# Splitting VectorE's rounding instructions of a quantisation over three steps of an attention loop

### Which function is being tuned?

```python
def _nearest_on_grid(x, grid):
    idx = jnp.clip(jnp.searchsorted(grid, x), 0, grid.shape[0] - 1)
    idx_lo = jnp.maximum(idx - 1, 0)
    v_hi = grid[idx]
    v_lo = grid[idx_lo]
    return jnp.where(jnp.abs(x - v_lo) <= jnp.abs(x - v_hi), v_lo, v_hi)

def _mx_quantize(t, eps=1e-30):
    rows, K = t.shape
    blocks = t.reshape(rows, K // BLOCK_SIZE, BLOCK_SIZE)
    scales = jnp.maximum(jnp.max(jnp.abs(blocks), axis=-1) / FP6_E2M3_MAX, eps)
    q = _nearest_on_grid(blocks / scales[..., None], _GRID)
    return (q, scales)
...
xq, xs = _mx_quantize(x2)
wq, ws = _mx_quantize(w2)
xd = (xq * xs[..., None]).reshape(x2.shape)
wd = (wq * ws[..., None]).reshape(w2.shape)
out = xd @ wd.T + bias
...
x = x + _layernorm(_L0_attn_ref(_layernorm(x, axis=-1), ...), axis=-1)
x = x + _layernorm(_L0_ffn_ref(_layernorm(x, axis=-1), L0_ffn_weight, L0_ffn_bias), axis=-1)
```

### Which lines change?

The three instructions of `quantise_round` and the two of `quantise_ties` and of `quantise_end` are dealt out anew; none is added or removed. The first (shift) goes to step 4 ahead of the split of the turned x, the second (round) stays behind it, the third (subtract) moves to step 5 with the two of the ties, and the last two move from the end of step 5 to step 6, behind the low part of q. In the tail their order is as before.

```diff
+            def quantise_shift(width):
+
+                gx, gs, gh = (g[:, 0:width] for g in (g_x, g_s, g_h))
+                stepped(dve.scalar_tensor_tensor(gs, gh, 1.5 * 2 ** 24, gx, ALU.mult, ALU.add))
+                settle()
+
             def quantise_round(width):
 
+                gs, gh, gy = (g[:, 0:width] for g in (g_s, g_h, g_y))
+                stepped(dve.scalar_tensor_tensor(gy, gh, -1.5 * 2 ** 24, gs, ALU.mult, ALU.add))
+                settle()
+
+            def quantise_ties(width):
+
                 gx, gs, gh, gy = (g[:, 0:width] for g in (g_x, g_s, g_h, g_y))
-
-                stepped(dve.scalar_tensor_tensor(gs, gh, 1.5 * 2 ** 24, gx, ALU.mult, ALU.add))
-                settle()
-                stepped(dve.scalar_tensor_tensor(gy, gh, -1.5 * 2 ** 24, gs, ALU.mult, ALU.add))
-                settle()
                 stepped(dve.tensor_tensor(gs, gy, gx, ALU.subtract))
                 settle()
-
-            def quantise_ties(width):
-
-                gx, gs, gh, gy = (g[:, 0:width] for g in (g_x, g_s, g_h, g_y))
                 stepped(dve.tensor_tensor(gs, gs, gh, ALU.is_equal))
...
                 for u in STEPS:
+                    width = 128 if c.first else N
                     if c.behind(u - 2):
                         finish_heads(c, u - 2)
                     if c.ahead(u + 1):
                         split_q(c, u + 1)
+                    if u == 6:
+                        quantise_end(width, wd_ready if c.first else xd_ready)
                     if c.ahead(group_of(u)[1]):
                         reduce_squares(c, u)
...
-                    width = 128 if c.first else N
                     if u == 4:
                         quantise_step(width)
+                        quantise_shift(width)
                     if u == 5:
                         quantise_ties(width)
-                        quantise_end(width, wd_ready if c.first else xd_ready)
...
                 quantise_step(N)
+                quantise_shift(N)
                 quantise_round(N)
```

More of the change, by code:

```diff
@@ L1287, in quantise_step, with quantise_round @@
                 settle()
-            def quantise_round(width):
-                gx, gs, gh, gy = (g[:, 0:width] for g in (g_x, g_s, g_h, g_y))
+            def quantise_shift(width):
+                gx, gs, gh = (g[:, 0:width] for g in (g_x, g_s, g_h))
                 stepped(dve.scalar_tensor_tensor(gs, gh, 1.5 * 2 ** 24, gx, ALU.mult, ALU.add))
                 settle()
+            def quantise_round(width):
+                gs, gh, gy = (g[:, 0:width] for g in (g_s, g_h, g_y))
                 stepped(dve.scalar_tensor_tensor(gy, gh, -1.5 * 2 ** 24, gs, ALU.mult, ALU.add))
-                settle()
-                stepped(dve.tensor_tensor(gs, gy, gx, ALU.subtract))
                 settle()
@@ L1302, in quantise_ties @@
                 gx, gs, gh, gy = (g[:, 0:width] for g in (g_x, g_s, g_h, g_y))
+                stepped(dve.tensor_tensor(gs, gy, gx, ALU.subtract))
+                settle()
                 stepped(dve.tensor_tensor(gs, gs, gh, ALU.is_equal))
```

### What did one profiled run look like?

One profiled execution on the slowest core, in us unless ns is written; L12 is line 12 of the kernel. 1 busy time (PEld: TensorE's weight loads), 2 busy tenths in 40 slices (PEclk: granted clock), 3 DMA queues, 4 the chain that ended last, 5 costly groups with the idle time before them and its releaser, 6 DMA issues.

```text
span 773.1 us, 20004 instructions
## 1 busy us (share of the span) xinstructions
PE 722.6 (93%) x6538; PEld 535.7 (69%) x6538; DVE 532.3 (69%) x1054; ACT 462.2 (60%) x805; POOL 450.9 (58%) x1173
## 2 busy tenths in 40 slices
PE   4699999999999999999999999999999999999883
PEld 3476767876777777876668767777777767787563
DVE  6746655688658875688666886488756886468537
ACT  4546766466646766577664767467665676647510
POOL 4136665467645675567654675466755676646840
PEclk9779999999999999999999999999999999999996
DMA  6500000000100001000010000000010000100010
GB/s 151 103 3 2 3 2 15 1 3 1 29 14 0 1 0 42 0 0 1 1 42 0 1 0 28 14 0 1 0 42 0 0 0 0 29 2 2 1 28 15
DMA packets 16239, 11.19 MB, mean 14 GB/s; under 512 B 1563, under 2 KB 15403, under 8 KB 16093
## 3 DMA queue, kind: packets, MB, share of 16 engines
q1 hardware_dynamic: 15534, 8.80, 4.5%
q0 software_dynamic: 640, 1.69, 1.0%
HBM read 8.32 MB, written 2.16 MB: 14 GB/s over the span
## 4 chain that ended last, share of the span: by engine, by line
PE 80%; DVE 9%; ACT 5%; issue 3%; POOL 2%; DMA 0%; DVEq 0%; SPq 0%; ACTq 0%; POOLq 0%
PE ps_scores L865 20%; PE ps_heads L884 16%; PE ps_work L913 10%; PE ps_work L928 7%; PE ps_work L811 6%; PE ps_work L813 5%; PE ps_work L812 5%; PE ps_work L896 5%; PE ps_work L894 2%; DVE qn L1241 1%; DVE q_lo L1259 1%; ACT k_hi L658 1%; PE ps_work L950 1%; POOL probs L524 1%; POOL added L538 1%
## 5 line engine op out<-in xcount | busy, mean ns | idle before, releaser
L524 POOL TENSOR_SCALAR_AFFINE_SELECT probs<-probs 128x128 f32<-128x128 f32 (+1 forms) x512 | 132.8, 297 | 248.3 <-ACT probs L620 240.4
L620 ACT ACTIVATE probs<-ps_scores 128x1024 f32<-128x1024 f32 (+2 forms) x192 | 170.2, 887 | 81.5 <-PE ps_scores L865 80.9
L548 POOL TENSOR_TENSOR added<-added,probs 128x258 f32<-128x258 f32 (+2 forms) x384 | 165.3, 437 | 20.3 <-issue 0.2
L884 PE MATMUL ps_heads<-probs,v_sb 128*64 128x512 f32 (+4 forms) x1280 | 156.9, 389 | 0.9 <-POOL probs L524 0.9
L884 PEld LDWEIGHTS ps_heads<-probs,v_sb 128*64 128x64 f32 x1280 | 82.0, 136 | 81.3 <-issue 69.9
L538 POOL TENSOR_TENSOR added<-probs 128x386 f32<-128x386 f32 x128 | 115.5, 924 | 0.0
L865 PE MATMUL ps_scores<-q_hi,k_hi 64*128 64x512 f32 (+4 forms) x640 | 104.8, 322 | 0.0
L643 ACT ACTIVATE r_s<-ps_work 128x512 f32<-128x512 f32 x64 | 38.3, 599 | 110.4 <-PE ps_work L896 110.3
L865 PE MATMUL ps_scores<-q_lo,k_hi 64*128 64x512 f32 (+4 forms) x640 | 94.4, 289 | 0.0
L865 PE MATMUL ps_scores<-q_hi,k_lo 64*128 64x512 f32 (+4 forms) x640 | 94.0, 288 | 0.0
L1224 DVE TENSOR_REDUCE ss<-sq 128x16 f32<-128x1024 f32 x64 | 77.8, 1216 | 22.2 <-ACT sq L632 21.7
(11 more groups left out here) (175 smaller groups left out, 1402.9 us busy)
## 6 DMA issues: line engine op xcount, KB each, us to landing
x_in<-in_L_attn_x_dram SPq DMA_DIRECT2D x8, 256.0 KB, 2.8
x<-in_L_attn_x_dram SPq DMA_DIRECT2D x8, 256.0 KB, 3.0
out_dram<-g_s SPq DMA_DIRECT2D x7, 256.0 KB, 2.4
heads<-in_L_attn_Wkv_dram SPq DMA_DIRECT2D x2, 512.0 KB, 5.6
k_rows<-in_krows_dram POOLq DMA_DIRECT2D x2, 493.9 KB, 12.3
heads<-in_L_attn_Wq_dram SPq DMA_DIRECT2D x1, 512.0 KB, 7.7
wout_sb<-in_L_attn_Wout_dram SPq DMA_DIRECT2D x1, 512.0 KB, 15.0
k_rows<-in_krows_dram POOLq DMA_DIRECT2D x2, 164.6 KB, 6.4
```

Source lines behind the costliest of these rows:

```text
L524: last = pool.affine_select(out=tk, in_=tk, compare_op=ALU.is_ge, fill=0.0, base=0, pattern=[[1, width]], channel_multiplier=-1)
L548: pool.tensor_tensor(a[:, at:], a[:, at:], p[:, PCOL[kt]:PCOL[kt] + QN[kt]], ALU.add) \
L620: act.activation(probs_sb[v % 2][:, :, p0:p0 + CW[j]], ps_scores[:, k % 4:k % 4 + 2, 0:CW[j]], ACT.Exp) \
L884: mm = pe.matmul(ps_heads[HALF[half], Q0[kt]:], v_sb[:, kt, h0:h0 + DH], probs[u % 2][half][:, PCOL[kt]:PCOL[kt] + QN[kt]], start=(kt == 0 ...
```

### What were the times without the change?

| | |
|---|---|
| median of 3 runs | 776.0 us (771.01 to 777.56) |
| profiled execution | 774.71 us, span 773.1 us |
| TensorE matmul busy | 722.6 us (93%) |
| VectorE busy | 532.3 us (69%) |
| ScalarE busy | 462.2 us (60%) |
| GpSimd busy | 450.9 us (58%) |
| chain that ended last | TensorE 80%, VectorE 9%, ScalarE 5%, issue 3%, GpSimd 2% |

### Did it help?

Run time stayed within half a per cent, down by 0.48%.

| | before | after |
|---|---|---|
| median of 20 runs | 774.99 us (770.86 to 777.56) | 770.54 us (768.01 to 774.27) |
| ratio after/before | | 0.9952, 95% interval 0.9937 to 0.9968 |
| profiled execution | 774.71 us, span 773.1 us | 773.69 us, span 772.1 us |
| turn of xd to turn of xd, mean of five | 89.88 us | 89.48 us |

The kernel is 0.5% faster. The two profiled spans must not be set against each other directly: TensorE's mean granted clock between 25 and 65 us was 0.81 in the execution before and 0.74 in the one after, and the first turn of quantised data began at 104.20 and 105.89 us. The period of the loop, from one turn of xd in step 6 to the next, lies behind that stretch; over five periods it comes from the starts 192.62 and 642.03 us before, 193.99 and 641.38 us after.

A forecast was written before the change was run, and what follows sets the result against it. TensorE was taken to bound the kernel (93% busy). A net 0.7 to 0.8 us in each of seven sequences gave 5 to 6 us, hence 770.5 us, range 766.5 to 776.0.

The forecast's parts named there:

- 7 x 1.18 = 8.3 us at most: Step 5: TensorE's 1.18 us wait for the low part of q goes in each of seven sequences, 8.3 us at most.
- the shift was to be free: Step 4: the shift fills VectorE's 0.58 us wait for the turned x's high part, delaying the split little over 0.1 us.
- 1.18 - 0.2 - 0.3: Net gain per sequence: the step 5 wait less allowances for GpSimd and a later turn of xd, 0.7 to 0.8 us.
- a later turn of xd: Step 6: the last two instructions stand ahead of qn's reduction, so qn and the turn of xd come 0 to 0.6 us later.
- a shorter step 5 in exchange: Step 5's tail becomes shorter by about 1.2 us because the last two instructions move to step 6.
- GpSimd as the next limit: Step 5: GpSimd's masks and sums may become the next limit and keep 0.1 to 0.3 us of each sequence's gain.

### Why was the prediction right in its direction and too high in its gain?

**The main cause.** The kernel became faster because TensorE no longer waits 1.18 us in step 5 of each of the six sequences of the loop for the low part of q, without which it cannot turn k. VectorE has two instructions fewer to do ahead of it there: the shift (the first of the rounding), now ahead of the split that makes the low part of the turned x, and the subtract (the third), now behind the normalised k. TensorE's total wait for the low part of q fell from 13.6 to 5.7 us; in the last body the wait of step 5 fell from 1.26 to 0.53 us only. With the subtract alone taken from that place (the shift put back behind the split) the wait was 0.47 us, with both taken it was gone, and with neither (only the last two instructions of the quantisation moved from step 5 to step 6) it was 1.19 us and the kernel was no faster: 776.28 us, ratio 1.0017 (0.9986 to 1.0047).

**What was right.** The prediction named this wait, put it at 7 x 1.18 = 8.3 us at most, for the six sequences of the loop and the last body, and the lists of waits show 7.9 us gone. It forecast 770.5 us; the median was 770.54 us. That agreement is luck in part: it counted down from 776.0 us, the median of three runs, and the median of 20 was 774.99 us. It forecast a gain of 0.7% (770.5/776.0 = 0.993), and 0.5% was measured (ratio 0.9952, 0.9937 to 0.9968).

**The step that failed: the shift was to be free.** The prediction let the shift fill the 0.58 us in which VectorE waits for the high part of the turned x, and delay its split by little over 0.1 us, at no price. It summed 1.18 - 0.2 - 0.3, or 0.7 to 0.8 us of gain a sequence, where 0.2 us stood for GpSimd and 0.3 us for a later turn of xd; the period fell by 1.18 - 0.25 - 0.53 = 0.40 us, from 89.88 to 89.48 us. Of the two waits that were left, the 0.25 us are the shift's own. The split came 0.40 us behind the end of ScalarE's instruction (355.57 us, split at 355.97 us), against 0.03 us before, and TensorE waited 0.25 us for it. The change makes VectorE wait for the shift's completion ahead of the split, which does not need its result; the chain of waits shows the shift's end at 355.77 us, then two entries of VectorE's sequencer, and only then the split:

```profile
355.06 0.70 DVE g_s L1292
355.77 0.03 issue
355.80 0.04 DVEq L1073
355.84 0.05 issue
355.88 0.04 DVEq L1204
355.92 0.04 issue
355.97 0.70 DVE xlnT_lo L1205
```

With that wait moved to the round, the next instruction that needs the result, the 0.25 us were gone and the kernel took 763.21 us in four executions, ratio to the kernel before 0.9872 (0.9816 to 0.9927).

**The turn of xd.** TensorE turns the quantised data (xd) in step 6, once VectorE has normalised q there (qn). The prediction let qn come 0 to 0.6 us later, with 0.3 us as its middle; TensorE's wait there grew by 0.53 us (0.23 to 0.76 us), so 3.1 us in six sequences. It took two things together, the shift with its completion wait in step 4 and the last two instructions in step 6: with the completion wait moved to the round, with the shift put back behind the split, or with the last two put back in step 5, the wait was 0.23 us as before, and with only the last two moved it was 0.32 us. So the last two in step 6 did not cause it by their plain length.

What links the two is read from one profile against another, as no run altered GpSimd. Compared with the kernel whose completion wait was moved, and counted from the turn of x in step 4, VectorE's subtract in step 5 came 0.31 us later, while GpSimd's masks began at the same place. GpSimd ended two masks in 0.54 us in place of 0.99 us and began its additions 0.45 us earlier, and VectorE's next instruction, the comparison, now fell inside them: it took 1.25 us in place of 0.69 us. The last two then began inside the next additions and took 1.02 + 0.84 us in place of 0.68 + 0.69 us. That is about 1.05 us in all. About half of it was taken up by idle time that VectorE had in the other kernel, of which 0.33 us stood ahead of the low part of k; the rest is the 0.53 us.

The Trainium skill, "SBUF — State Buffer", section "Who interferes with whom", says that a VectorE instruction with two inputs in SBUF contends with a GpSimd instruction that reads SBUF and that the order of issue decides which one blocks. For the additions the trace agrees, with 1.25 us for a comparison begun inside them and 0.69 us for one begun 0.09 us ahead of them. For the masks it is less plain: the last two, begun inside a row of six masks, kept their 0.68 and 0.69 us, and it was the masks that became longer. Whether the loser stands still for the whole of the other's instruction is not shown here.

**Moving the last two.** The prediction took the move of the last two instructions from step 5 to step 6 into its sum as a price, with a shorter step 5 in exchange. It gave nothing: with them put back at the end of step 5 the low part of q in step 6 came only 0.19 us late, the turn of xd waited 0.23 us, and the period was 89.09 us against 89.48 us. In whole executions the two cannot be told apart (ratio 0.9942, 0.9918 to 0.9966, against 0.9952, 0.9937 to 0.9968). Which place is better once the completion wait is moved was not tried.

**GpSimd as the next limit.** The prediction kept back 0.1 to 0.3 us a sequence for GpSimd's masks and sums in step 5. No such wait came in the loop, so this term was nothing; one of 0.7 us came near the end of the last sequence, ahead of the sums, where before the change TensorE waited 0.5 us for the masks.

**The sum.** From the first turn of quantised data to the last the profiles show 622.88 us before (104.20 to 727.08) and 619.43 us after (105.89 to 725.32), 3.45 us less, and behind it 46.02 and 46.78 us, 0.76 us more: 2.7 us less in all. That lies at the lower end of what was measured, 0.32 to 0.63% of 774.99 us, or 2.5 to 4.9 us.

### What carries over to other kernels?

An instruction put into an engine's idle time is not free if its completion is waited for ahead of the next, independent instruction: put that wait where the result is used. A piece of work taken off one wait should be followed to the next two places where the engines meet, here the split of the turned x and the turn of xd, and a delay of a quarter of a microsecond can bring one engine's work to overlap another's and, as here, cost twice as much again. Where a profile begins with a stretch of lowered clock, compare the loop's period and the waits rather than the spans.

### What did the runs show of the hardware that was not expected?

VectorE's comparison of two 128x512 tiles in SBUF took 0.69 or 1.25 us according to whether it began 0.09 us ahead of GpSimd's additions or inside them. Beside masks GpSimd paid: with VectorE's last two beside them, six masks took 2.29 us in place of 1.34 us. Beside additions both did: the last two took 1.02 + 0.84 us, and the six additions 3.54 us in place of 2.88 us. The time from the shift's end to the split behind it was 0.20 us with the completion wait between them (355.77 to 355.97 us), and without it the split's record began 0.08 us ahead of the end of the shift's (348.59 us against 347.98 + 0.69 us).
